# A four-layer diffusion transformer on eight cores: the static plan of engine orders and PSUM banks made anew from other stage costs and bonuses

## The diff under test

Every stage cost is set again; the plan's model takes a hand-over time by engine, a stretch of 1.08 on all TensorE work and a switch between kinds of PE tiling, and drops the model of a cold TensorE. The bonuses by site, by stage and for all (about 60 numbers) give way to two tables of several hundred: one by kind of stage, site and lane, one by single stage. `KEEP_BUSY` has other places and counts. The trace of before has 131 identity products; the kernel after has 186. No instruction of a stage is changed, only order, banks, slots and these products.

```diff
 COSTS = {
-    "blocks 0": (("vector", 1.1),), "blocks 1": (("scalar", 1.65),),
-    "raw": (("tensor", 0.9),), "scores": (("vector", 1.25),), "scores topk": (("scalar", 0.5),),
+    "blocks 0": (("vector", 0.53),), "blocks 1": (("scalar", 0.8),),
+    "raw": (("tensor", 1.0),), "scores": (("vector", 1.32),), "scores topk": (("scalar", 0.48),),
...
-    "select": (("vector", 1.15),), "shift": (("pool", 2.1),),
-    "exp": (("scalar", 0.6),), "exp topk": (("scalar", 1.2), ("pool", 1.25)),
-    "probs": (("tensor", 0.45), ("scalar", 0.5)), "values": (("tensor", 0.46),), "o4": (("scalar", 0.5),),
+    "select": (("vector", 1.02),), "select out": (("vector", 1.535),), "shift": (("pool", 2.05),),
+    "exp": (("scalar", 0.53),), "exp topk": (("scalar", 1.03), ("pool", 1.27)),
+    "probs": (("tensor", 0.44), ("scalar", 0.48)), "values": (("tensor", 0.3),), "o4": (("scalar", 0.48),),
...
+SEEN_AFTER = {"tensor": 0.21, "scalar": 0.145, "vector": 0.12, "pool": 0.05, "sync": 0.05, "DMA": 0.05}
+SEES_AFTER = {"tensor": 0.04, "pool": 0.05}
 HAND_OVER = 0.2
+STRETCH, SWITCH = 1.08, 0.095
+TILING = {"raw": "4 rows", "raw maxima": "2 rows", "raw core": "2 rows", "values": "columns",
+          "core values": "columns", "mods": "columns"}
...
-PAUSE, COLD = 2.0, 3.4
...
-AHEAD = {"self0": (60.3, 58.3), "cross0": (20.7, 0.7), "mlp0": (-20, -40), "cross1": (140, 58.6),
...
+AHEAD = {("bias", "self0", 0): -1286.5, ("bias", "self0", 1): -540.9, ("blocks", "self0", 0): 35.8,
...
-KEEP_BUSY = {("out", "cross0", 0, 0): 1, ("probs", "cross0", 0, 0, 2): 7, ("probs", "cross0", 1, 0, 0): 4,
...
+KEEP_BUSY = {("gate", "self0", 15): 1, ("gate", "self0", 2): 1, ("gate", "self0", 21): 2,
+             ("mod columns", "self0", "late", 0): 7, ("mod columns", "self0", "late", 2): 4,
+             ("mods", "self0", "late", 1): 10, ("out", "self0", 0, 1): 1, ("output", "self0", 0, 1): 2,
...
-EXTRA = 0.22
+EXTRA = 0.213
...
-            first[part] += AHEAD_OF_ALL.get(what, 0)
-            if what in LANE_STAGES:
-                first[part] += AHEAD.get(name, (0, 0))[k[0]]
-            else:
-                first[part] += AHEAD_BY_STAGE.get(what, {}).get(k[0] if what == "mods" else name, 0)
+            first[part] += AHEAD.get((what, name, *k[:1]), 0)
+            first[part] += AHEAD_ALONE.get((what, name, *k), 0)
...
             if engine == "tensor":
-                if at - free_at[engine] > PAUSE:
-                    cold_until = at + COLD
-                end += min(self.cost(*part), max(0.0, (cold_until - at) / 2))
+                what, si, *k = part[0]
+                extra = EXTRA * KEEP_BUSY.get((what, SITES[si]["name"], *k), 0)
+                end = at + STRETCH * (self.cost(*part) + extra)
+                if TILING.get(part[0][0]) != tiling:
+                    tiling = TILING.get(part[0][0])
+                    end += SWITCH
             ends[part] = end
+            seen[part] = end + SEEN_AFTER[engine]
...
-                slots[pool][i] = (end + HAND_OVER, who)
+                slots[pool][i] = (seen[part] + SEES_AFTER["tensor"], who)
...
-                    ready[a_] = max(ends[n] for n in self.needs[a_]) + HAND_OVER
+                    ready[a_] = max(seen[n] for n in self.needs[a_]) + SEES_AFTER.get(self.parts[a_[0]][a_[1]][0], 0.0)
...
-                        add(("select", *unit, step), "select", needs=[ready],
+                        add(("select", *unit, step), "select out" if step % 2 else "select", needs=[ready],
```

More of the change, by code:

```diff
@@ L218 @@
 COSTS = {
[L219 to L224, removed]
@@ L232 @@
[L232 to L238, removed]
@@ L246 @@
[L246 to L250, removed]
+    "stats": (("vector", 0.56), ("pool", 0.86)), "norm": (("vector", 0.33),), "bias": (("pool", 1.27),),
@@ new lines @@
+    "bias gated": (("pool", 2.07),),
+    "turn in": (("tensor", 0.44), ("scalar", 0.9)), "turn in plain": (("tensor", 0.44), ("scalar", 0.55)),
+    "turn in mlp": (("tensor", 0.44), ("scalar", 1.81), ("vector", 0.6)),
+    "q": (("tensor", 1.73), ("scalar", 0.73)), "q full": (("tensor", 1.73), ("scalar", 0.73), ("vector", 0.79)),
+    "k": (("tensor", 1.73), ("scalar", 0.73)), "k full": (("tensor", 1.73), ("scalar", 0.73), ("vector", 0.79)),
+    "v": (("tensor", 1.73), ("vector", 0.6)),
+    "blocks 0": (("vector", 0.53),), "blocks 1": (("scalar", 0.8),),
@@ new lines @@
+    "raw": (("tensor", 1.0),), "scores": (("vector", 1.32),), "scores topk": (("scalar", 0.48),),
+    "scores win": (("vector", 0.6),), "exp win": (("scalar", 1.0),),
+    "select": (("vector", 1.02),), "select out": (("vector", 1.535),), "shift": (("pool", 2.05),),
+    "exp": (("scalar", 0.53),), "exp topk": (("scalar", 1.03), ("pool", 1.27)),
+    "probs": (("tensor", 0.44), ("scalar", 0.48)), "values": (("tensor", 0.3),), "o4": (("scalar", 0.48),),
+    "split": (("tensor", 0.44), ("vector", 0.62)), "output": (("tensor", 0.22), ("scalar", 0.27)),
@@ new lines @@
+    "out": (("tensor", 0.87), ("vector", 0.36)), "gate weights": (("pool", 1.27),),
+    "down": (("tensor", 0.7),), "out mlp": (("tensor", 0.7), ("vector", 0.79)),
+    "context stats": (("vector", 0.57), ("pool", 0.86)), "context norm": (("vector", 0.33),),
+    "context turn": (("tensor", 0.22), ("scalar", 0.33)),
+    "context keys": (("tensor", 0.86), ("scalar", 0.4), ("vector", 0.38)),
+    "context values": (("tensor", 0.86), ("vector", 0.52)),
+    "up swiglu": (("tensor", 1.41), ("scalar", 0.36), ("vector", 1.18)),
@@ new lines @@
+    "up gelu": (("tensor", 1.41), ("scalar", 0.72), ("vector", 1.33)),
+    "weights": (("scalar", 0.95), ("pool", 2.35)),
+    "load": (("sync", 2.5), ("DMA", 10)), "load mods": (("sync", 1.5), ("DMA", 6)),
+    "mods": (("tensor", 0.9), ("vector", 0.33)),
+    "mod columns": (("tensor", 0.22), ("scalar", 0.07), ("pool", 0.3)), "gate": (("tensor", 0.43), ("scalar", 0.27)),
+    "selectors": (("pool", 4.9),), "gather": (("tensor", 0.47), ("scalar", 0.48)),
+    "raw maxima": (("tensor", 0.33),), "maxima": (("vector", 0.6),),
@@ L251 @@
+    "maxima rows": (("vector", 0.28), ("tensor", 0.11), ("scalar", 0.17), ("sync", 1.3), ("DMA", 1.9)),
+    "raw core": (("tensor", 0.23),), "core scores": (("scalar", 0.485),), "core values": (("tensor", 0.455),),
+    "core o4": (("scalar", 0.28),), "core split": (("tensor", 0.22), ("vector", 0.44)),
+    "back": (("tensor", 0.44), ("scalar", 0.49)),
 }
@@ L272 @@
 UNIT_STAGES = ("scores", "select", "shift", "exp", "probs", "values")
-AHEAD = {"self0": (60.3, 58.3), "cross0": (20.7, 0.7), "mlp0": (-20, -40), "cross1": (140, 58.6),
[L276 to L292, removed]
-KEEP_BUSY = {("out", "cross0", 0, 0): 1, ("probs", "cross0", 0, 0, 2): 7, ("probs", "cross0", 1, 0, 0): 4,
-             ("q", "cross0", 1): 3, ("split", "cross0", 1, 0): 2, ("values", "cross0", 1, 0, 0): 1,
-             ("context turn", "cross1"): 7, ("output", "cross1", 0, 0): 2, ("probs", "cross1", 0, 0, 1): 1,
[6 rows of a table removed]
[L304 to L312, removed]
@@ L313 @@
-EXTRA = 0.22
+AHEAD = {("bias", "self0", 0): -1286.5, ("bias", "self0", 1): -540.9, ("blocks", "self0", 0): 35.8,
[5 rows of a table added]
+         ("load mods", "self0", "late"): -375.5, ("load x", "self0", 0): -0.4,
+         ("mod columns", "self0", "early"): -1240.7, ("mod columns", "self0", "late"): -4689.2,
+         ("mods", "self0", "early"): -867, ("mods", "self0", "late"): -15.5, ("norm", "self0", 0): -59.7,
[8 rows of a table added]
+         ("context keys", "cross0"): 135.6, ("context turn", "cross0"): -2575.8, ("context values", "cross0"): -33,
+         ("exp", "cross0", 0): 30.8, ("exp", "cross0", 1): 1008.8, ("gate weights", "cross0"): 12.7,
[16 rows of a table added]
+         ("context keys", "cross1"): -44.1, ("context norm", "cross1"): -332.7, ("context stats", "cross1"): -183.7,
+         ("context turn", "cross1"): 619.9, ("context values", "cross1"): 61.6, ("exp", "cross1", 1): -44.1,
[10 rows of a table added]
+         ("core scores", "self2", 0): -552.3, ("core scores", "self2", 1): 25.2, ("core split", "self2", 0): 114.6,
+         ("core split", "self2", 1): 213.9, ("core values", "self2", 0): -62.5, ("core values", "self2", 1): -1936.1,
+         ("gate weights", "self2"): -275.1, ("gather", "self2", 0): -1371.5, ("gather", "self2", 1): 99.6,
+         ("k", "self2", 0): 65.2, ("k", "self2", 1): 198.2, ("load", "self2"): -233.3, ("maxima", "self2", 0): 271.3,
+         ("maxima", "self2", 1): 1197.1, ("maxima rows", "self2", 0): 2460.2, ("maxima rows", "self2", 1): 1549.7,
+         ("norm", "self2", 0): 940.9, ("norm", "self2", 1): 243.9, ("out", "self2", 0): -3.3,
+         ("out", "self2", 1): 492.9, ("q", "self2", 0): -436.4, ("q", "self2", 1): -737.7,
+         ("raw core", "self2", 0): 2196.4, ("raw core", "self2", 1): 1051, ("raw maxima", "self2", 0): 2120.1,
+         ("raw maxima", "self2", 1): 99.8, ("selectors", "self2"): 67.4, ("stats", "self2", 0): -3.3,
```

(135 more changed lines are left out.)

15 lines of the change are left out of this document (2 added, 13 removed), and 266 rows, old and new, of tables (AHEAD, AHEAD_ALONE, KEEP_BUSY).

## The computation

```python
# layer 0: windowed self-attention (window 128, roll 64), top-k cross-attention (16 of 64), SwiGLU (1024)
x = x + self_attn(ln(x) * (1 + sc_msa) + sh_msa) * g_msa
x = x + topk_cross_attn(ln(x) * (1 + sc_mca) + sh_mca, ctx) * g_mca
x = x + swiglu(ln(x) * (1 + sc_mlp) + sh_mlp) * g_mlp
# layer 1: cross-attention, both inputs modulated
x = x + (attend(q(ada_ln(x)), kv(ada_ln(ctx))) @ Wp + bp)
# layers 2 and 3: full self-attention over 512 rows, cross-attention, GELU MLP (1024)
x = x + gate_a * proj(attend(modulate(ln(x))))
x = x + cproj(attend(ln(x), ctx))          # layer 2 normalises ctx, layer 3 doesn't
x = x + gate_m * mlp2(gelu(mlp1(modulate(ln(x)))))
```

## The kernel as it stood

| what | value |
|---|---|
| median of 3 runs | 444.15 us (443.4 to 445.63) |
| profiled execution: its own time, the first of the 3 | 445.63 us |
| span of the profiled execution, core 3 | 445.3 us |
| spans of the 8 cores | 431.3 to 445.3 us |
| PE busy | 393.6 us (88%) |
| DVE busy | 280.8 us (63%) |
| ACT busy | 240.3 us (54%) |
| POOL busy | 137.9 us (31%) |

### Profiler output for the unedited kernel

The page is one execution under the profiler, slowest core; times in us unless marked ns, Lnnn a source line. Parts: engine busy times, 40 slices in busy tenths (PEclk is TensorE's granted clock), DMA queues, the critical chain, the costliest instruction groups (busy, mean ns, idle before and its releaser), DMA issues. The chain is left out here.

```text
span 445.3 us, 8922 instructions; the slowest of 8 cores (431.3 to 445.3 us)
## 1 busy us (share of the span) xinstructions
PE 393.6 (88%) x3153; PEld 306.6 (69%) x3153; DVE 280.8 (63%) x929; ACT 240.3 (54%) x524; POOL 137.9 (31%) x186
## 2 busy tenths in 40 slices
PE   8999999167799998979899999988899997989776
PEld 8875867156489997768765555577699874438566
DVE  3325458999658577585388996275696459613454
ACT  1669865434474121775554777844661575572551
POOL 6105265555864005475300000102321353002030
PEclk9888888655888888998998999999999997899999
DMA  7996604000003002300400000003040600000000
GB/s 195 262 338 205 254 2 119 1 1 2 0 1 119 0 2 68 133 2 0 119 1 3 3 4 2 2 1 119 2 121 0 202 2 1 2 3 1 0 1 24
DMA packets 8879, 25.83 MB, mean 58 GB/s; under 512 B 930, under 2 KB 4484, under 8 KB 7556
## 3 DMA queue, kind: packets, MB, share of 16 engines
q1 hardware_dynamic: 8836, 25.27, 18.0%
HBM read 24.90 MB, written 0.26 MB: 57 GB/s over the span
## 5 line engine op out<-in xcount | busy, mean ns | idle before, releaser
L1020 POOL TENSOR_SCALAR rstd<-mv 128x1 f32<-128x1 f32 x36 | 8.6, 238 | 202.0 <-DVE mv L1348 200.3
L1505 DVE TENSOR_REDUCE nm<-pad 128x1 f32<-128x512 f32 x96 | 59.7, 683 | 11.6 <-PE pad L1854 11.5
L1253 ACT ACTIVATE pr<-pad 128x512 f32<-128x512 f32 x96 | 50.8, 601 | 18.9 <-PE pad L1876 18.8
L1545 PE MATMUL pad<-ident 128*128 128x128 f32 x262 | 45.3, 316 | 3.9 <-POOL ident L955 1.6
L1683 PE MATMUL pad<-ident,pr 128*128 128x128 f32 x176 | 30.5, 311 | 16.8 <-POOL pr L1077 12.9
L1545 PEld LDWEIGHTS pad<-ident 128*128 128x128 f32 x262 | 39.4, 223 | 8.5 <-ACT O L1196 2.0
L1083 POOL TENSOR_TENSOR wL<-wM,wH 128x1024 fp32r<-128x1024 f32 x14 | 33.2, 2370 | 29.5 <-ACT wH L1231 29.4
L1613 PE MATMUL pad<-hT,wA 128*128 128x256 f32 (+1 forms) x152 | 38.4, 405 | 3.0 <-ACT hT L1098 3.0
L1683 PEld LDWEIGHTS pad<-ident,pr 128*128 128x128 f32 x176 | 22.3, 157 | 24.2 <-ACT pr L1179 15.4
L1451 DVE TENSOR_REDUCE mx<-pad 128x8 f32<-128x512 f32 (+1 forms) x36 | 23.7, 684 | 23.1 <-PE pad L1672 16.0
L1613 PEld LDWEIGHTS pad<-hT,wA 128*128 128x128 f32 x152 | 29.5, 210 | 8.9 <-issue 2.9
(11 more groups left out here) (154 smaller groups left out, 916.4 us busy)
## 6 DMA issues: line engine op xcount, KB each, us to landing
mod_late<-in_modulations SPq DMA_DIRECT2D x4, 1024.0 KB, 13.1
wM<-in_L_xcond_w_m SPq DMA_DIRECT2D x1, 2048.0 KB, 16.0
wM<-in_L_xcond_W_mlp SPq DMA_DIRECT2D x2, 1024.0 KB, 6.0
wM<-in_L_xcond_fc_w SPq DMA_DIRECT2D x2, 1024.0 KB, 6.6
mod_early<-in_modulations SPq DMA_DIRECT2D x1, 1792.0 KB, 15.4
...
```

The lines of the kernel that those rows point to most:

```text
L1253: act.activation(pr[:, pr_slot[who], :], whole(bank_of[who]), ACT.Exp, scale=SCALE) \
L1505: dve.tensor_reduce(nm[:, n % 2, r, m:m + 1], whole(bank_of[what, si, u, g, r, m]), AX.X, ALU.max, negate=True).then_inc(vector.sem, vecto ...
L1545: mm(whole(bank)[:, 0:P], ident[:, :], ident[:, :], start=True, stop=True)
```

## On the chip

Faster: a run takes 4.6% less time than it did.

The kernel after takes 424.11 us, median of 4 runs (423.52 to 424.73), against 444.62 us for the kernel before, measured again in 4 runs (443.4 to 445.63): ratio 0.954, 95% interval 0.9494 to 0.9585, 20.5 us less. Ratios leave out executions that several cores at a lower granted clock make over 1.5% longer than the fastest.

What follows compares the result with a forecast made beforehand. It took PE on core 3, the slowest, as the bound, busy 393.6 of 445.3 us, with only idle time to win. 444.15 - 14 (idle time) + 5 (identity products) - 3 (clock held) = 432 us, 8 in 10 between 419 and 447 us.

Steps and rivals of the forecast that it cites:

- idle term: PE on core 3, the slowest: a little over a quarter of its 52 us idle time would go, 14 us.
- The room lies in the top-k stretch: From 80 to 120 us DVE is busy 38.04 of 40 us, PE 23.17; PE waits 12.9 us for masked probabilities.
- From 120 to 360 us is work that order hardly moves: PE leaves only about 14 us open in this stretch; the rest is work that order hardly moves.
- The last 85 us have room: In the last 85 us PE has 70.20 us and no engine is full, so the plan should tighten the end.
- a cost of 5 us: 55 further identity products, most at waits in self0 and cross0: 19 us if all on the path, a quarter counted.
- a return of 3 us: The further identity products may hold the clock, low in core 3's first three stretches; only 3 us granted.
- The rival: Prices traced at one clock misfit a core at 0.81, half the added products on the path: 452 us; slower 0.18.

## Afterwards

### Why the forecast held, and where it was off

The forecast was 432 us in a range of 419 to 447, and faster. The kernel took 424.11 us instead of 444.62. The direction was right, and so was the place where most idle time lay. The idle term was too small, and one step, on what order can move, was wrong.

**The main cause.** The new order runs lane 0 a site ahead of lane 1 and packs PE's work of cross0, the site with the top-k selection on DVE, more tightly. While the selection runs, PE does 269 matmuls of stages where it did 142: the end of lane 1's self0 and all the modulations still due. So when the selection is over and lane 1 finishes cross0, PE can do all of lane 0's first MLP product (of the matmuls that read the high half of its input 64 of 128, 10.4 us of PE busy time), where the kernel before had done 9 by that site's end. With just lane 0's MLP put back behind cross0, and everything else of the new plan kept, the kernel took 445.5 us, level with the 443.5 us of the kernel before beside it; so this overlap is worth some 21 us in the new order, part of it because PE's clock falls when the work is gone. Two things made it possible, as the traces show: lane 0 leaves cross0 8 us earlier, and the last two split weight pieces are made from 101.8 us instead of 119.4, as the modulations that they wait for end by 100 us instead of 116. In the kernel before the pieces came last, 6 us behind lane 0's input. The old order with only these pieces pulled forward wasn't tried, nor the earlier start of the selection alone.

**"The room lies in the top-k stretch" was right; a gain of 14 us from idle time was too small.** The forecast took a little over a quarter of 52 us. Over the cores that weren't held at a granted clock of 0.81 (four of each kernel, medians) PE's idle time went from 56.3 to 34.2 us, 22 us less, and its busy time from 379.7 to 382.1 us. Between 80 and 120 us 7 us of idle time went (13.9 to 6.8), and on the slowest core of each kernel PE's wait for the masked probabilities there fell from 12.9 to 1.1 us.

**"From 120 to 360 us is work that order hardly moves" was the step that failed.** PE was nearly full there, but work that fills a full stretch can be carried out of it into one where another engine is the limit, and 6 us of idle time went even here (16.5 to 10.3). On cores that weren't held at 0.81, mlp0 went from 35.3 to 28.5 us, cross1 from 37.0 to 30.4 and self2 from 87.4 to 78.8, while the end of cross0 came 4 us later. I read a full PE as a floor for the stretch; it is one only for the work that must be in it.

**"The last 85 us have room" found nothing.** Self3, cross3 and mlp3 took 97.2 us before and 95.3 after. With the old sequence and products for these three sites alone, the stretch from self3 to the program's end took 102.7 us on a core at full clock but for the usual falls, against 99.9 us: about 3 us, as in the whole kernel (426.9 against 424.1 us). The new plan had counted on 12 us here, and got them on one core of sixteen alone, whose clock never fell: self3 in 50.6 us. On the others the clock went to 0.50 for 7 to 24 us in the middle of self3, which took 53 to 60 us. With 24 more products ahead of that point it fell on no core, and the runs in which every core kept a mean granted clock of 0.95 or more took 419.9 us instead of 424.2. A plan that prices each stage by one duration and has dropped its model of a cold TensorE can't see that.

**The identity products: a cost of 5 us and a return of 3 us, 2 us in all, is about what they did.** Without any product ahead of a stage, the new order takes 427.9 us and the old one 451.6. So the order alone is worth 23.7 us, and the change of products gave back 3 of them, within a scatter of a few us. All products together earn about 4 us in the new order and 8 in the old: they are no part of the gain. Not all of the 23.7 us is less waiting: without products the old order lets the clock fall to 0.50 for 44 us in cross0 on most cores, the new one for 14 to 18 us, and PE's busy time is 366.3 us in the one and 361.4 in the other (medians of the cores). Low clock inside a stretch that DVE bounds is nearly free: in the old order cores with 17 and with 27 us at 0.50 both took 65.6 us for cross0.

**The rival, prices that don't fit a core at 0.81 and a slower kernel at 452 us, didn't come about.** Two cores of the kernel after that spent 154 and 157 us at 0.81 still had spans of 423.7 and 428.6 us, where the other six had 409.9 to 422.7. The cores of the old order that were never held at 0.81 end 20 us after those of the new one (medians of the last addition into `x` 433.3 and 413.5 us), so the luck of that clock doesn't explain the result either.
